# An expert bias added by VectorE instead of a matmul, with later gate counts and earlier rows

## What was changed

1. TensorE no longer puts b1 into the bank. b1 is written flat to DRAM and broadcast from there to all 128 partitions of a free tile (8 x 512 numbers each), and VectorE adds the expert's row to the bank in `add_b1`, into SBUF. Gelu then works in place in SBUF.
2. VectorE's order within a block is add_b1(k), rest_x(k+2), rest_h(k-1), take_y(k-2). The copy of the output place moves from VectorE to GpSimd.
3. The fetched rows live in other tiles, and the first is asked for once the scores of the last task but one and the v of the last are done, ahead of the last task's values.
4. The steps of the gates stand at later heads, and TensorE asks for their counts later. More blocks stand between the last pieces of the attention and the gates.
5. Of the four quarters of the sum at the end, the second is added by GpSimd instead of TensorE.

```diff
-        b1_rows = flat(kstack[1]).rearrange("p (e f) -> p e f", e=EXPERTS)
+        b1_all = flat(kstack[1]).bitcast(F32).rearrange("p (e f) -> p e f", e=EXPERTS)
...
-        xg = row_of(in_probs, NX * FF, NG, ROW)
+        xg = row_of(flat(qstack[2]).bitcast(F32), P, 6, ROW) + [flat(xn)[:, 0:ROW], xnT[:, 0:ROW]]
...
+                        sp.dma_start(b1_dram, b1.rearrange("e f -> (e f)")).then_inc(b_out, 16)
...
+                sp.dma_start(flat(kstack[1]).bitcast(F32), b1_dram.partition_broadcast(P)).then_inc(b1_in, 16)
...
-                        sp.wait_ge(pv_ready, GROUPS * TASKS)
+                        sp.wait_ge(st_ready, HEADS * (TASKS - 1))
+                        sp.wait_ge(v_ready, TASKS)
...
                     if k >= 2:
-                        pe.wait_ge(gelu_done, k - 1)
-                    nc.tensor.matmul(h_bank[k % 2][:], ones_rows, b1_rows[:, e, :], start=True, stop=False)
+                        pe.wait_ge(add_done, k - 1)
                     pe.wait_ge(xh_done, k + 1)
                     for w, v in ((w1h, xh), (w1l, xh)):
-                        nc.tensor.matmul(h_bank[k % 2][:], v[k % NX], w[:, e, :], start=False, stop=False)
+                        nc.tensor.matmul(h_bank[k % 2][:], v[k % NX], w[:, e, :], start=(w is w1h), stop=False)
...
                         if h == 2 and main is not None:
+                            if s == TASKS - 2:
+                                pe.wait_ge(index_ready, 1)
                             max_rows(main, 1)
...
                         if h == 11 and mid is not None:
-                            if s == TASKS - 3:
-                                pe.wait_ge(index_ready, 1)
                             max_rows(mid, 0)
-                        if s == TASKS - 3 and h == 9:
+                        if s == TASKS - 3 and h == 12:
                             count_spots(0)
-                        if s == TASKS - 1 and h == 4:
+                        if s == TASKS - 1 and h == 7:
...
                 turn_x(1)
+                block_step(0)
                 tail_zt()
-                block_step(0)
+                block_step(1)
                 tail_z2()
+                block_step(2)
                 count_spots(2)
-                block_step(1)
                 tail_out()
-                block_step(2)
                 block_step(3)
+                block_step(4)
+                block_step(5)
                 tail_x1()
-                block_step(4)
+                block_step(6)
                 tail_logits()
-                block_step(5)
-                block_step(6)
+                block_step(7)
+                block_step(8)
+                block_step(9)
                 count_spots(3)
-                for k in range(7, NBLK + 2):
+                for k in range(10, NBLK + 2):
                     block_step(k)
-                for q in range(1, QUARTERS):
+                for q in range(2, QUARTERS):
...
-                    act.wait_ge(up_done, k + 1)
-                    if k >= NX:
-                        act.wait_ge(htr_done, k - NX + 1)
-                    nc.scalar.activation(hs[k % NX], h_bank[k % 2][:], ACT.Gelu).then_inc(gelu_done, 1)
+                    act.wait_ge(add_done, k + 1)
+                    nc.scalar.activation(hs[k % NX], hs[k % NX], ACT.Gelu).then_inc(gelu_done, 1)
...
-                    nc.vector.tensor_copy(give[:, k:k + 1], xg[k % NG][:, PLACE:PLACE + 1]).then_inc(place_done, 1)
+
+                def add_b1(k):
+
+                    if k >= NBLK:
+                        return
+                    if k == 0:
+                        dve.wait_ge(b1_in, 16)
+                        dve.wait_ge(pv_ready, GROUPS * TASKS)
+                    e = dve.value_load(expert_of[0:1, k:k + 1], min_val=0, max_val=EXPERTS - 1)
+                    dve.wait_ge(up_done, k + 1)
+                    if k >= NX:
+                        dve.wait_ge(htr_done, k - NX + 1)
+                    nc.vector.tensor_tensor(hs[k % NX], h_bank[k % 2][:], b1_all[:, e, :], ALU.add).then_inc(add_done, 1)
...
-                            if h == 2: gate_scores(0)
-                            if h == 5: gate_first(0)
-                            if h == 7: gate_second(0)
-                            if h == 8: gate_shares(0)
-                            if h == 9: gate_index(0)
+                            if h == 1: gate_scores(0)
+                            if h == 3: gate_first(0)
+                            if h == 6: gate_second(0)
+                            if h == 9: gate_shares(0)
+                            if h == 13: gate_index(0)
                         if s == TASKS - 2:
                             if h == 7: gate_alt(0)
                         if s == TASKS - 1:
                             if h == 0: gate_scores(1)
-                            if h == 1: block_table(0)
-                            if h == 2:
-                                gate_first(1)
-                                gate_second(1)
-                                gate_shares(1)
-                                gate_alt(1)
-                            if h == 5: gate_index(1)
-                            if h == 9: block_table(1)
+                            if h == 1: gate_first(1)
+                            if h == 2: gate_second(1)
+                            if h == 4: gate_shares(1)
+                            if h == 5: block_table(0)
+                            if h == 6: gate_alt(1)
+                            if h == 8: gate_index(1)
+                            if h == 11: block_table(1)
...
+                    add_b1(k)
                     rest_x(k + 2)
                     rest_h(k - 1)
                     take_y(k - 2)
...
+                    pool.wait_ge(xg_in[k % NG], 16 * (k // NG + 1))
+                    nc.gpsimd.tensor_scalar(give[:, k:k + 1], xg[k % NG][:, PLACE:PLACE + 1], 1.0, 1.0, ALU.mult, ALU.mult).then_inc(place_done, 1)
+                    pool.wait_ge(place_done, k + 1)
...
+                to, tiles = sums[1].rearrange("p (i d) -> p i d", i=BT), slice(BT, 2 * BT)
+                pool.wait_ge(y_back[1], 16)
+                link(nc.gpsimd.tensor_tensor(to, y_rows[:, tiles, 0], y_rows[:, tiles, 1], ALU.add))
+                nc.gpsimd.tensor_tensor(to, to, rows[:, tiles, 0:D], ALU.add).then_inc(pool_sum, 1)
```

More of the change, by code:

```diff
@@ L96, in build @@
     y_dram = nc.dram_tensor("expert_out", (TOP * TOKENS, D), F32, kind="Internal").ap()
+    b1_dram = nc.dram_tensor("b1_flat", (EXPERTS * FF,), F32, kind="Internal").ap()
     bias_dram = nc.dram_tensor("bias_parts", (2, BIASES), F32, kind="Internal").ap()
@@ L154, in build @@
         sent = [sem(f"sent{i}") for i in range(len(PHASES))]
-        shares_ready = sem("shares_ready")
+        b1_in, add_done = sem("b1_in"), sem("add_done")
+        shares_ready, pool_sum = sem("shares_ready"), sem("pool_sum")
         b_split, b_out, b_in, ones_set = (sem(n) for n in ("b_split", "b_out", "b_in", "ones_set"))
@@ L279, in build @@
         h_bank, ht_bank, y_bank, xt_bank = banks[0:2], banks[2:4], (banks[5], banks[4]), banks[6]
-        first_sum = in_probs[:, NX * FF:NX * FF + TB]
-        sums = (first_sum, banks[6], banks[0], banks[1])
+        first_sum, second_sum = row_of(in_probs, NX * FF, 2, TB)
+        sums = (first_sum, second_sum, banks[0], banks[1])
         GATE_TILES = [slice(0, 8), slice(8, 12), slice(12, 14), slice(14, 16)]
@@ L366, in _ @@
                             sp.dma_start(bias_dram[i].rearrange("(r d) -> r d", d=P), of.bitcast(F32)).then_inc(b_out, 16)
-                sp.wait_ge(b_out, 32)
+                sp.wait_ge(b_out, 48)
                 sp.wait_ge(st_ready, HEADS * (TASKS - 2))
-                for to, at, n in ((kstack[1], 0, EXPERTS * FF), (qstack[1], EXPERTS * FF, EXPERTS * D)):
-                    sp.dma_start(flat(to)[0:2, 0:n].bitcast(F32), bias_dram[:, at:at + n]).then_inc(b_in, 16)
+                sp.dma_start(flat(qstack[1])[0:2, 0:EXPERTS * D].bitcast(F32), bias_dram[:, EXPERTS * FF:BIASES]).then_inc(b_in, 16)
+                sp.dma_start(flat(kstack[1]).bitcast(F32), b1_dram.partition_broadcast(P)).then_inc(b1_in, 16)
                 def get_rows(k):
@@ L412, in count_spots @@
                         pe.wait_ge(route_in, 48)
-                        pe.wait_ge(mrow_taken, 2 * mid)
+                        pe.wait_ge(mrow_taken, 2 * mid + 1)
                     if part == 1:
@@ L448, in up @@
                         pe.wait_ge(ones_set, 1)
-                        pe.wait_ge(b_in, 32)
+                        pe.wait_ge(b_in, 16)
                     if k >= 2:
-                        pe.wait_ge(gelu_done, k - 1)
-                    nc.tensor.matmul(h_bank[k % 2][:], ones_rows, b1_rows[:, e, :], start=True, stop=False)
+                        pe.wait_ge(add_done, k - 1)
                     pe.wait_ge(xh_done, k + 1)
                     for w, v in ((w1h, xh), (w1l, xh)):
```

(61 more changed lines are left out.)

## The computation

```python
x = x + attn(_layernorm(x))                  # 16 heads of 8, plus its own input
# second layer, on _layernorm(x):
x1 = layernorm(x + attn_out) * g1 + be1
gate_probs = softmax(x1 @ Wg + bg)           # 8 experts
topk_p, topk_i = top_k(gate_probs, 2);  topk_p /= sum(topk_p)
comb = sum(one_hot(topk_i, E) * topk_p[..., None], axis=-2)
h = gelu(einsum('bsd,edf->bsef', x1, W1) + b1, approximate=False)   # FF = 512
y = einsum('bsef,efd->bsed', h, W2) + b2
out = layernorm(x1 + einsum('bse,bsed->bsd', comb, y)) * g2 + be2
x = x + out
```

## Where the time went without the edit

| what | value |
|---|---|
| time, median of 3 runs | 473.63 us (471.01 to 473.99) |
| the profiled execution | 470.04 us, its span 468.2 us |
| busy over the span | PE 86%, VectorE 67%, ScalarE 65%, GpSimd 56% |
| 190 to 260 us, attention tasks of the second layer | PE 68.8 us busy of 70 us |
| 260 to 360 us, gates, last tasks, first blocks | PE 75.6 us busy of 100 us |
| 360 to 440 us, blocks 9 to 38 | PE 78.9 us busy of 80 us, VectorE 42.1 us |
| distance from one block to the next there | 2.51 us (gelu starts at 391.47 and at 393.98) |
| 440 to 468.2 us, the sum and the last layer norm | PE 9.7 us busy |

### Its profile

How to read it: one execution, slowest core, us unless ns; L and a number is a source line. 1 busy time by engine, 2 the same in 40 slices (tenths; PEclk the granted TensorE clock), 3 DMA queues, 4 the chain that set the end, 5 groups by cost and what they waited for, 6 DMA issues and landing times.

```text
span 468.2 us, 10479 instructions
## 1 busy us (share of the span) xinstructions
PE 401.1 (86%) x3153; PEld 290.2 (62%) x3153; DVE 312.9 (67%) x831; ACT 303.4 (65%) x682; POOL 264.5 (56%) x423
## 2 busy tenths in 40 slices
PE   2488999999999999999999779585788999999480
PEld 1255666667666666766766446353677999999430
DVE  2667777677777877878877968766457555554254
ACT  4546877778888787877877546653374666666222
POOL 8745644646588867579658056746525344344342
PEclk9999999999999999999999979987888999999866
DMA  4388755876454642331322301103111221120142
GB/s 118 102 230 229 249 187 144 253 247 181 99 174 119 165 104 65 60 97 48 83 96 65 70 15 36 35 13 88 40 35 43 61 59 42 44 56 30 50 163 67
DMA packets 40810, 47.54 MB, mean 102 GB/s; under 512 B 5923, under 2 KB 33954, under 8 KB 40754
## 3 DMA queue, kind: packets, MB, share of 16 engines
q1 hardware_dynamic: 38452, 42.64, 32.5%
q0 software_dynamic: 2304, 4.24, 2.8%
HBM read 24.10 MB, written 23.22 MB: 101 GB/s over the span
## 4 chain that ended last, share of the span: by engine, by line
PE 55%; POOL 14%; DVE 12%; issue 6%; DMA 5%; SPq 4%; ACT 2%; POOLq 0%; ACTq 0%; DVEq 0%
PE bank L588 10%; PE bank L610 8%; PE bank L552 8%; PE bank L455 4%; DVE negmax L1157 3%; PE bank L485 3%; PE bank L469 3%; PE bank L490 3%; PE bank L530 3%; PE bank L452 2%; PE bank L570 2%; PE bank L457 2%; PE bank L626 1%; POOL parts L1387 1%; DMA qk_parts<-parts 1%
## 5 line engine op out<-in xcount | busy, mean ns | idle before, releaser
L1157 DVE TENSOR_REDUCE negmax<-bank 128x2 f32<-128x512 f32 x256 | 169.7, 686 | 66.7 <-PE bank L552 66.5
L815 ACT ACTIVATE probs<-bank 128x512 f32<-128x512 f32 x256 | 144.6, 597 | 39.3 <-PE bank L588 37.9
L588 PE MATMUL bank<-qstack,kstack 128*128 128x256 f32 x512 | 122.6, 323 | 1.4 <-DVE negmax L1157 0.8
L552 PE MATMUL bank<-kstack,qstack 96*128 96x512 f32 x256 | 105.3, 417 | 9.1 <-DVE negmax L1157 5.5
L588 PEld LDWEIGHTS bank<-qstack,kstack 128*128 128x128 f32 x512 | 83.4, 193 | 38.6 <-ACT probs L815 20.1
L1312 POOL DMA_INDIRECT expert_out<-probs,qk x39 | 38.0, 975 | 60.8 <-DVE probs L1092 59.7
L610 PE MATMUL bank<-probs,vones 128*18 128x256 f32 x1024 | 69.5, 390 | 0.0
L552 PEld LDWEIGHTS bank<-kstack,qstack 96*128 96x128 f32 x256 | 49.7, 195 | 13.9 <-issue 7.8
L746 ACT ACTIVATE probs<-bank 128x512 f32<-128x512 f32 x39 | 23.3, 597 | 30.0 <-PE bank L457 29.9
L610 PEld LDWEIGHTS bank<-probs,vones 128*18 128x18 f32 x1024 | 24.0, 98 | 28.7 <-issue 14.0
L800 ACT ACTIVATE qstack<-bank 32x128 fp32r<-32x128 f32 x128 | 34.2, 267 | 10.0 <-PE bank L570 8.3
(11 more groups left out here) (193 smaller groups left out, 754.1 us busy)
## 6 DMA issues: line engine op xcount, KB each, us to landing
slots<-rows SPq DMA_DIRECT2D x17, 520.0 KB, 4.8
qk_parts<-parts SPq DMA_DIRECT2D x16, 512.0 KB, 2.7
qstack<-qk_parts SPq DMA_DIRECT2D x48, 128.0 KB
kstack<-qk_parts SPq DMA_DIRECT2D x192, 32.0 KB
w_raw<-L_ffn_W SPq DMA_DIRECT2D x16, 256.0 KB, 4.8
probs<-slots SPq DMA_DIRECT2D x39, 65.0 KB, 1.8
w1h<-expert_out SPq DMA_DIRECT2D x4, 512.0 KB, 5.3
out<-probs SPq DMA_DIRECT2D x4, 256.0 KB, 2.3
```

What stands on the lines that cost most here:

```text
L552: nc.tensor.matmul(row_bank(mid, h)[:], q[0:BIAS_ROW, h // GH, i * P:i * P + P], k[0:BIAS_ROW, two:two + 2, :], start=True, stop=True).the ...
L588: mm = nc.tensor.matmul(st_bank[n % 3][:, i * SEQ:i * SEQ + SEQ], kstack[main % 3][:, head, i * P:i * P + P], qstack[main % 3][:, head // ...
L815: nc.scalar.activation(probs[:, n % NP].rearrange("p i t -> p (i t)"), st_bank[n % 3][:], ACT.Exp, scale=SCALE).then_inc(exp_done, 1)
L1157: nc.vector.tensor_reduce(negmax[mid % 2][:, two:two + 2, i], row_bank(mid, h)[:].rearrange("p (j t) -> p j t", j=2), AX.X, ALU.max, negat ...
```

## Measured

The edit cost 5.3% of the run time.

The changed kernel takes 496.88 us (median of 4, 495.08 to 500.36) against 472.32 us before: the ratio is 1.053, with a 95% interval of 1.045 to 1.062. It is slower by 5%. The profiled execution has a span of 493.3 us, against 468.2 us before, so 25.1 us more.

A forecast was written before the change was run, and what follows sets the result against it. The prediction took TensorE's matmul queue as the bound at 2.51 us per block, replaced by VectorE's loop at 3.05 us: 473.6 + 16 - 9, about 480 us, with a range of 466 to 493 us.

The forecast's parts named there:

- The loop's length: Steady blocks: add, gelu, copy, remainder, scaled output, next add through VectorE and ScalarE; 2.97 us summed, 3.05 us estimated.
- the whole 0.35 us of the output: Loop's last step on VectorE: the scaled output of block k-2 takes 0.35 us, and only then add(k+1).
- The load and semaphore: VectorE's loop: register load of the expert's number and a semaphore, raising the sum from 2.97 to 3.05 us.
- 16 us for 30 blocks: From block 9 on: VectorE's loop replaces TensorE as the limit, 30 blocks times 0.54 us lost.
- What TensorE saves: TensorE's queue: removed b1 matmul held 0.28 us; unhindered, a block takes about 2.25 us, 30 blocks save 7 to 8 us.
- the sum of the first blocks: First blocks: they carry more work of VectorE themselves, so no more than the 9 us is won; no loss given.
- 9 us as saved by the later counts and the earlier rows: TensorE's waits for the gates' counts and first rows: of 13.7 us, 9 us counted as saved.
- That TensorE's matmuls or its clock had become slower: Rival C of the gelu-third experiment, on TensorE: time would stay at about 497 us; no chance given.
- That the later counts or the earlier rows cost the time: Rival D of the b1-matmul-back experiment, around the first blocks: 480 us or more; no chance given.

## Review

### Why the prediction had the right direction and the wrong size

The forecast was slower, at 480 us (466 to 493 us). The kernel took 496.9 us, 5.3% more than before, which lies above the range.

**The main cause is a loop of waits through VectorE and ScalarE, which the new add of b1 closes.** VectorE and ScalarE take their instructions in program order, as the timelines of the changed kernel show them. The add of block k is followed by gelu(k), then by two copies on ScalarE that stand behind gelu, then by the remainder and the scaled output on VectorE, and only behind these stands the add of block k+1. One round takes 3.12 us, where TensorE before needed 2.51 us per block. It is shown by moving gelu behind the two copies in ScalarE's order, with all work kept: blocks then took 2.47 us and the kernel 471.6 us, ratio 1.001 to the kernel before. It is shown a second time by giving b1 back to the matmul and leaving the rest of the change: blocks of 2.50 us, 462.3 us, ratio 0.978.

**The loop's length was right, in part by luck: two errors in it have opposite signs.** The prediction added it up from durations before the change to 2.97 us and put 3.05 us with the register load. It measures 3.12 us. Without the load it measured 2.90 us: the sum took the whole 0.35 us of the output as its step to the next add, and the add can start 0.26 us after it. The load and semaphore, put at 0.08 us, measured 0.22 us. So a steady block cost 0.61 us more and not 0.54 us: the last 27 blocks took 17.4 us more, where the forecast has 14.6 us for them, of 16 us for 30 blocks.

**What TensorE saves was right in size and of no use.** The removed matmul was priced at 0.28 us per block by the spacing of its row. With b1 left out altogether, blocks took 2.27 us instead of 2.50 us, so 0.23 us. In the changed kernel this only became idle time: TensorE was 17.2 us busy of 20 us from 400 us on.

**The step that failed is the sum of the first blocks.** The prediction counted 9 us as saved by the later counts and the earlier rows, and said of the first blocks only that they carry more work of VectorE and win no more: as a loss it put them at nothing. The 9 us are about right for all of the change but b1: with the b1 matmul put back the kernel ran 7.7 us faster than before (462.3 us against 470.0 us), and in the profiled executions 9.2 us (459.0 against 468.2 us), with TensorE's waits for the counts down from 10.2 to 1.2 us and for the first rows from 3.5 to 2.3 us. But the loop runs through the first eleven blocks too, and there it has the gates in it. VectorE ranks experts, turns counts into places and builds the table between one block's output and the next block's add. Before, a block went on through TensorE and ScalarE while VectorE did that, since up(k) and gelu(k) needed nothing from it but a remainder computed two steps ahead. Now each such piece delays gelu and all behind it. ScalarE's waits from 318 to 375 us (in total, times, longest) are all of one kind in the changed kernel:

```profile
ACT probs L747 <- DVE probs L1089: 34.8, 12, 5.1
```

Gelu waits for VectorE's add, where with the b1 matmul put back it waited 15.0 us for TensorE. Blocks 0 to 11 took 53.6 us, against 36.2 us with the b1 matmul put back: a term of 17.4 us. The forecast's 30 blocks reach three blocks into it with 0.54 us each, 1.6 us, so the sum lacked 15.8 us there and 1.9 us in the last 27 blocks, where 14.6 us stood for 16.5 us against the kernel with the b1 matmul: 17.7 us together, and the kernel took 16.9 us more than forecast. The spans add up: 468.2 - 9.2 + 17.4 + 16.5 are 492.9 us, and some 0.4 us before and behind make 493.3 us.

**Within this term the register load is a part that was priced too low.** It was in the estimate with a semaphore at 0.08 us per block. Left out by adding expert 0's row everywhere, it gave, in one execution, 12.7 us between the first and the last gelu (138.6 us to 125.9 us): 0.22 us in each undisturbed block, and 6.1 us in the first eleven, or 0.55 us each.

**The rivals.** That TensorE's matmuls or its clock had become slower does not explain the loss: in the steady blocks its granted clock is 0.99 to 1.00, and the loss goes away with a change of order on ScalarE alone. From 360 to 380 us the clock was down at 0.59, but there too the adds waited for VectorE's own queue: of the waits ahead of the adds from 300 to 375 us only two were for TensorE, 2.5 us in all, and both belong to blocks 0 and 1. That the later counts or the earlier rows cost the time is refuted by the kernel that keeps both and has the b1 matmul back: 462.3 us. That kernel also lacks the broadcast of b1, 2 MB. It is asked for at 276.7 us in the changed kernel, and no add waits for it; from 320 to 340 us the DMA engines are 5% busy there, against 9% with the matmul back. So nothing points to it as a cost of the blocks, though no run kept the broadcast and dropped the add.

How the 17.4 us of the first eleven blocks split between the loop's own 0.6 us per block, the gates' work and the load was not separated further; the runs give only that gelu's place is worth 8.2 us of the 53.6 us there, the load 6.1 us, and both together 13.2 us. The other 4.2 us, down to 36.2 us, have no run of their own; that they are the add behind the gates' work in VectorE's order is argued and not shown.

### What to carry to other kernels

Before work is moved from a full engine to one with a low busy share, follow one item around all engines in their program order: if the new instruction waits for the full engine and others behind it wait for each other, the engines form a loop, and where its length is more than the full engine's time per item, that length, and not any busy share, is the new period. Here VectorE went from 53% to 63% busy in the steady blocks, and that was no room at all. Then ask what else stands in that engine's order (here the gates), since all of it enters the loop from that moment; and look for a copy that can be put ahead of the newly delayed instruction, as one exchange in ScalarE's order took the kernel from 496.9 us to 471.6 us here, ratios of 1.053 and 1.001 to the kernel before. What is in front of the new instruction in its queue counts too: the register load was worth 0.2 us in each of 27 steady blocks, and with gelu moved it alone kept the blocks at 2.47 us, above TensorE's 2.27 us.

### What the runs showed of the hardware

A register load from SBUF on VectorE costs its queue more than the 0.30 us of its own row in the profile. The rows of VectorE's sequencer in the changed kernel (duration in ns as least, median, most, then first and last start):

```profile
L1085 DVEq TENSOR_LOAD <-qk x39: 299/305/553, 317.7 to 457.4; - x39
L1085 DVEq FUSED_REGOPS  x39: 190/190/206, 318.3 to 457.8; - x39
L1085 DVEq SEQ_ASSERT  x39: 23/23/35, 318.5 to 458.0; - x39
L1089 DVEq FUSED_REGOPS  x39: 57/57/65, 319.5 to 458.1; - x39
```

That is 0.30 + 0.19 + 0.02 = 0.52 us per block of the sequencer's time, and 0.06 us more at the line of the add, for its address. Where the instruction ahead of it was let through early, the load ran beside an instruction in progress, and 0.22 us of it showed (0.48 us against 0.26 us from the output to the next add). Where that instruction had itself just been waited for, as in the kernel with gelu behind the two copies, nearly the whole stood in the open: 0.82 us from the start of the output to the start of the add, against 0.32 us in that kernel without the load. The Trainium skill, "PSUM — Partial Sum Buffer", section "Engine vs sequencer instructions", states that VectorE's and ScalarE's queues are strictly first in, first out, and that instructions which run on the sequencer alone are a class apart from those sent to the engine. By the first of these rules the loop above must close, and the trace agrees with 3.12 us per block.

Gelu from SBUF in place was no faster than from PSUM: a median of 632 ns against 597 ns for the same 128x512.
